# A graph kernel's softmax round: laps of six units in place of seven, with a tail of four

## The diff under test

The softmax round's laps become six units, five gathered and the last picked. There are 32 laps (192 units) and then a tail of four gathered units, where there were 28 laps of seven. The picks per lap stay 49, spread over the first five units as before. The gather buffer has ten unit slots in place of twelve, and so 20 row slots in place of 24 in the first stage. ScalarE copies the picked unit's logits one unit ahead instead of two. VectorE, in the unit before the picked one, runs the back and the preparation of the next lap's indices (L1329) first and the front after; in the picked unit it writes three one-hot tiles of the next lap before the back and the rest after it. The message bank of a gathered unit is chosen by its place in the lap. The gathers' release by TensorE's transposes and the waits are renumbered for the new laps; the host's arrays of source indices are laid out by the new laps (left out below).

```diff
--- before.py
+++ after.py
@@ -30,11 +30,12 @@
 NP = NT * P
 K = 4
 UE = P * K
-LAP = 7
+LAP = 6
 LAPS = 2
 TURN = LAPS * LAP
-TURNS = -(-E // (2 * UE * TURN))
+TURNS = 16
 ALL_LAPS = LAPS * TURNS
+LATE_TAIL = 4
 LAYER_LAP = 6
 LAYER_TURN = LAPS * LAYER_LAP
 LAYER_TURNS = 16
@@ -42,7 +43,7 @@
 HEAD = 2
 TAIL = 2
 HOT_LAPS = HEAD + LAYER_LAPS
-UNITS = TURN * TURNS
+UNITS = TURN * TURNS + LATE_TAIL
 assert HEAD + LAYER_TURN * LAYER_TURNS + TAIL == UNITS
 FETCHED = LAP - 1
 SLOTS = LAPS * FETCHED
@@ -59,7 +60,7 @@
 CLEARS = 32
 EARLY_CLEARS = 3
 DVE_ROWS = 25
-ROW_SLOTS = 24
+ROW_SLOTS = 20
 assert 3 * NG <= NT
 EPS_LN = 1e-5
 EPS_MSG = 1e-7
@@ -71,9 +72,9 @@
 NEAR = 2 * (UE + 1)
 AWAY = NEAR // 3 + 2
 assert NEAR % 3 == 0 and NEAR // 2 % 2 == 1
-LATE = (10, 10, 10, 10, 9, 0, 0)
+LATE = (10, 10, 10, 10, 9, 0)
 LAYER_PICKS = (8, 8, 8, 8, 8, 9)
-assert UNITS * 2 * UE >= E and LATE[-1] == 0 and sum(LATE) == LAP * LAP == NT
+assert UNITS * 2 * UE >= E and LATE[-1] == 0 and sum(LATE) == NT
 assert sum(LAYER_PICKS) == NT and (LAPS * NT) % OH_SLOTS == 0 and CREDIT > OH_SLOTS and CREDIT > TURN
 
 F32 = mybir.dt.float32
@@ -109,9 +110,7 @@
 
 def back_to(j):
 
-    if dense(j):
-        return LAP
-    return 3 if j % LAP >= 3 else 4
+    return LAP if dense(j) or j % LAP == 2 else 3
 
 
 def attr_rows(x):
@@ -294,7 +293,7 @@
             return G[:, n // 2].rearrange("p k h f -> p (k h f)")[:, n % 2 * ROW:(n % 2 + 1) * ROW].bitcast(I32)
 
         def message_bank(j):
-            return psD if dense(j) else psM[slot(j) % 3]
+            return psD if dense(j) else psM[j % LAP % 3]
 
         def update_columns(g):
             return V[:, g % 2].rearrange("p k h f -> p (k h f)")
@@ -431,7 +430,7 @@
         layer_keep_l = keep_d[:, HEAD * UE:HEAD * UE + (LAYER_LAPS + 1) * LAYER_LAP * UE].rearrange("h (l e) -> h l e", e=LAYER_LAP * UE)
         layer_rows_l = layer_rows.rearrange("(l e) -> l e", e=NEAR)
         src_l = src.rearrange("(l p k) -> l p k", p=P, k=FETCHED * 2 * K)
-        keep_next = keep_d[:, 1:1 + HALF].rearrange("h (l e) -> h l e", e=PAD)
+        keep_next = keep_d[:, 1:1 + (ALL_LAPS + 1) * PAD].rearrange("h (l e) -> h l e", e=PAD)
         rows_l = src_rows.rearrange("(l e) -> l e", e=NEAR)
         attr_u = attr.rearrange("c (u e) -> u c e", e=UE)
         start_u = start_rows[0:EP, :].rearrange("(h u p k) f -> h u p k f", h=2, p=P, k=K)
@@ -630,18 +629,19 @@
                 sp.dma_start(seam_msg[:, h, :], table[bass.ds(node, 1), :]).then_inc(seam_parts_in, 16)
 
             def turn(i, last=False):
-                for q in range(LAPS - 1 if last else LAPS):
+                for q in range(LAPS):
                     v = i * TURN + q * LAP
                     sp.wait_ge(s_ready, done(v + LAYERS * UNITS))
                     load_keep(i * LAPS + (q + 1), 1 - q)
+                    if last and q == LAPS - 1:
+                        continue
                     sp.wait_ge(away_ready, i * LAPS + (LAYERS * HOT_LAPS + q + 2))
                     sp.sem_inc(sp_turn, 1)
                     load_near(i * LAPS + (q + 1))
-                    if not last:
-                        g = slot(q * LAP + FETCHED - 1)
-                        sp.wait_ge(gathered[g], i * 128 + fetched_late(g))
-                        sp.sem_inc(sp_turn, 1)
-                        load_idx(i * LAPS + (q + 2), q)
+                    g = slot(q * LAP + FETCHED - 1)
+                    sp.wait_ge(gathered[g], i * 128 + fetched_late(g))
+                    sp.sem_inc(sp_turn, 1)
+                    load_idx(i * LAPS + (q + 2), q)
 
             with sp.Fori(0, TURNS - 1) as i:
                 turn(i)
@@ -743,12 +743,17 @@
                 round_edges(l)
             round_edges(LAYERS - 1)
             pool.wait_ge(table_stored, 16 * NG * (LAYERS + 1))
+            def late_fetch(i, j):
+                q = j // LAP
+                fetch(i * TURN + (j + LAYERS * UNITS), TURN, i * 16 + ((LAYERS * (LAYER_TURNS + 1 - q) + q) * 16 + 16), q,
+                      slot(j), j % LAP * 2 * K)
+
             with pool.Fori(0, TURNS) as i:
                 for j in range(TURN):
                     if not dense(j):
-                        q = j // LAP
-                        fetch(i * TURN + (j + LAYERS * UNITS), TURN, i * 16 + ((LAYERS * (LAYER_TURNS + 1 - q) + q) * 16 + 16), q,
-                              slot(j), j % LAP * 2 * K)
+                        late_fetch(i, j)
+            for j in range(LATE_TAIL):
+                late_fetch(TURNS, j)
             W = (LAYERS + 1) * UNITS
             for r in range(2):
                 pool.wait_ge(s_stored[r], 32 * (1 + W // 2))
@@ -939,10 +944,12 @@
                 for h in range(2):
                     act.dma_start(numden_u[h, v], So[:, r, h * K * 2 * D:(h + 1) * K * 2 * D]).then_inc(s_stored[r], 16)
 
-            def turn(i, first=False, last=False):
+            def turn(i, first=False):
                 for j in range(TURN):
                     middle(i, j)
-                    if not (last and j >= TURN - 2):
+                    if dense(j + 1):
+                        front(*after(i, j))
+                    if not dense(j + 2):
                         front(*after(*after(i, j)))
                     if not (first and j == 0):
                         back(*ahead(i, j))
@@ -950,10 +957,14 @@
             front(0, 0)
             front(0, 1)
             turn(0, first=True)
-            with act.Fori(1, TURNS - 1) as i:
+            with act.Fori(1, TURNS) as i:
                 turn(i)
-            turn(TURNS - 1, last=True)
-            back(TURNS - 1, TURN - 1)
+            for j in range(LATE_TAIL):
+                middle(TURNS, j)
+                if j + 2 < LATE_TAIL:
+                    front(TURNS, j + 2)
+                back(*ahead(TURNS, j))
+            back(TURNS, LATE_TAIL - 1)
             act.wait_ge(seam_diff, 1)
             nc.scalar.activation(seam_f, seam_max, ACT.Exp).then_inc(seam_exp, 1)
             for g, (c0, n) in enumerate(GROUPS):
@@ -1152,20 +1163,20 @@
                 for a in late_steps(x):
                     pick(q, a, oh_ready, (i * LAPS + q) * NT + (LATE_HOTS + a + 1))
 
-            def back(i, j):
+            def back(i, j, in_tail=False):
                 w, r = i * TURN + j + LAYERS * UNITS, j % 2
                 pe.wait_ge(s_ready, done(w))
                 pe.wait_ge(so_ready, freed(w, 1))
                 for tile, bank in ((sT, psS[0]), (afill, psV[0])):
                     for k in range(K):
                         ins = pe.transpose(bank[:, k * P:(k + 1) * P], by_k(tile[:, r, :], k), ident[:, :])
-                        if j % LAP == LAP - 3 and tile is sT and k == 0:
+                        if j % LAP == LAP - 4 and tile is sT and k == 0 and not in_tail:
                             ins.then_inc(b_ready, 1)
                 ins.then_inc(s_turned, 1)
 
-            def turn(i, first=False, last=False):
+            def turn(i, first=False):
                 for j in range(TURN):
-                    if not dense(j + 2) and not (last and j >= TURN - 2):
+                    if not dense(j + 2):
                         front(*after(*after(i, j)))
                     picks(i, j)
                     if not (first and j == 0):
@@ -1175,10 +1186,13 @@
             front(0, 0)
             front(0, 1)
             turn(0, first=True)
-            with pe.Fori(1, TURNS - 1) as i:
+            with pe.Fori(1, TURNS) as i:
                 turn(i)
-            turn(TURNS - 1, last=True)
-            back(TURNS - 1, TURN - 1)
+            for j in range(LATE_TAIL):
+                if j + 2 < LATE_TAIL:
+                    front(TURNS, j + 2)
+                back(*ahead(TURNS, j), in_tail=j > 0)
+            back(TURNS, LATE_TAIL - 1, in_tail=True)
 
             pe.wait_ge(mlp_loaded, 80)
             def last_product(g):
@@ -1532,20 +1546,31 @@
                 dve.wait_ge(den_ready, done(v))
                 dve.wait_ge(s_ready, done(w))
 
-            def late_hot(i, j):
+            def late_hot(i, j, some=slice(None)):
 
                 q, x = j // LAP, j % LAP
-                for a in late_steps(x):
+                for a in late_steps(x)[some]:
                     hot(i * LAPS + (LAYERS * HOT_LAPS + q), q, a, late=True)
 
             def turn(i, last=False):
                 for j in range(TURN):
-                    if not (last and j == TURN - 1):
+                    ends = last and j // LAP == LAPS - 1
+                    if dense(j + 1):
+                        back(i, j)
+                        if not ends:
+                            spread(i * LAPS + (LAYERS * HOT_LAPS + j // LAP + 1), 1 - j // LAP, late=True)
+                        front(*after(i, j))
+                    elif dense(j):
+                        front(*after(i, j))
+                        if not ends:
+                            late_hot(*after(i, j), slice(0, 3))
+                        back(i, j)
+                        if not ends:
```

(26 more changed lines are left out.)

## What the kernel has to compute

```python
msg = relu(x[src]) + EPS               # 200000 x 64
logits = msg * t
seg_max = segment_max(logits, dst)
e = exp(logits - seg_max[dst])
denom = segment_sum(e, dst)
w = e / denom[dst]
agg = segment_sum(msg * w, dst)
out = agg + x
h = relu(out @ W1 + b1)
return h @ W2 + b2
```

## Where the time went without the edit

| | before |
|---|---|
| median of the runs | 7389.1 us |
| the profiled execution, its own time | 7388.43 us |
| its span in the trace | 7386.4 us |
| TensorE busy | 6334.9 us (86%) |
| VectorE busy | 6398.1 us (87%) |
| ScalarE busy | 2938.5 us (40%) |
| GpSimd busy | 5423.0 us (73%) |

### Its profile

The page is one execution under the profiler, slowest core; times in us unless marked ns, Lnnn a source line. Parts: engine busy times, 40 slices in busy tenths (PEclk is TensorE's granted clock), DMA queues, the critical chain, the costliest instruction groups (busy, mean ns, idle before and its releaser), DMA issues. The chain is left out here.

```text
span 7386.4 us, 157168 instructions
## 1 busy us (share of the span) xinstructions
PE 6334.9 (86%) x49135; PEld 3554.4 (48%) x49135; DVE 6398.1 (87%) x9424; ACT 2938.5 (40%) x4203; POOL 5423.0 (73%) x5636
## 2 busy tenths in 40 slices
PE   2999999999799999999789999999967777777776
PEld 2555555555455555555445555555534444444444
DVE  5899999999599999999779999999977888888886
ACT  2333333334234333343334333433324554545453
POOL 3777777777677777777677777777767777777774
PEclk9999999999799999999889999999968888888886
DMA  9344444444244444444334444444423444444442
GB/s 360 93 116 117 117 113 117 119 113 114 57 115 120 113 116 119 115 112 119 93 77 117 116 119 115 113 118 116 116 67 114 133 133 133 134 132 134 129 134 85
DMA packets 1183261, 885.54 MB, mean 120 GB/s; under 512 B 803667, under 2 KB 956310, under 8 KB 1182806
## 3 DMA queue, kind: packets, MB, share of 16 engines
q1 hardware_dynamic: 747782, 381.93, 18.8%
q0 software_dynamic: 180848, 191.17, 12.3%
q10 hardware_dynamic: 254304, 308.44, 11.9%
HBM read 506.58 MB, written 374.35 MB: 119 GB/s over the span
## 5 line engine op out<-in xcount | busy, mean ns | idle before, releaser
L700 POOL DMA_INDIRECT G<-table,idx x5232 | 4997.5, 955 | 1617.8 <-issue 1611.1
L1026 PE MATMUL psN<-oh,pieces 128*64 128x512 bf16 x36456 | 4227.1, 389 | 31.2 <-DVE big L1525 15.8
L1337 DVE TENSOR_SCALAR oh<-away 128x1026 bf16<-128x1026 int16 (+1 forms) x5765 | 3234.5, 623 | 124.8 <-PE psN L1026 35.4
L1026 PEld LDWEIGHTS psN<-oh,pieces 128*64 128x64 bf16 x36456 | 2068.9, 112 | 1953.7 <-issue 209.3
L819 ACT ACTIVATE psN<-pre 128x512 f32<-128x512 f32 x588 | 353.8, 602 | 2757.4 <-DVE pre L1378 2665.8
L1384 DVE TENSOR_TENSOR_SCAN sT<-keep,sT,psN 128x512 f32<-128x512 uint8 x588 | 747.4, 1271 | 51.2 <-ACT psN L819 47.4
L1369 DVE TENSOR_TENSOR_SCAN afill<-keep,afill,psV 128x512 f32<-128x512 uint8 x588 | 747.8, 1272 | 21.4 <-PE psV L1049 16.8
L807 ACT ACTIVATE oh<-apart 128x1026 bf16<-128x1026 bf16 x613 | 650.8, 1062 | 279.0 <-PE psB L1026 156.2
L803 ACT ACTIVATE apart<-away,lane_minus 128x1026 bf16<-128x1026 int16 x613 | 696.2, 1136 | 73.2 <-DVE away L1329 69.0
L1057 PE MATMUL psB<-At,wc 32*128 32x512 f32 x984 | 366.7, 684 | 327.7 <-DMA At<-attr 246.2
L1035 PE MATMUL psS<-ident,sT 128*128 128x128 f32 x2364 | 414.5, 301 | 133.8 <-DVE sT L1384 133.8
(11 more groups left out here) (155 smaller groups left out, 4240.3 us busy)
## 6 DMA issues: line engine op xcount, KB each, us to landing
V<-start_rows SPq DMA_DIRECT2D x1176, 128.0 KB
sums<-So ACTq DMA_DIRECT2D x1176, 128.0 KB
numden<-So ACTq DMA_DIRECT2D x392, 256.0 KB
G<-table,idx POOLq DMA_INDIRECT x5232
near<-layer_rows SPq DMA_DIRECT2D x103, 513.0 KB
start_rows<-So SPq DMA_DIRECT2D x32, 1617.0 KB, 13.8
maxima<-big ACTq DMA_DIRECT2D x196, 256.0 KB
keep<-keep_d SPq DMA_DIRECT2D x198, 192.0 KB
```

The source lines that it names most:

```text
L700: pool.indirect_dma_start(out=G[:, g, k, h, :], out_offset=None, in_=table, in_offset=bass.IndirectOffsetOnAxis(ap=idx[:, q, c + 2 * k + h ...
L1026: ins = pe.matmul(bank[D * h:D * h + D, :], pieces[:, a, s, :], oh[:, n, h, 0:UE], start=(bank is psD and a == 0 and s == 0), stop=False, ...
L1337: ts(hot_rows(oh_at(q, a), late), away_rows(q, late), float(a), None, ALU.is_equal).then_inc(oh_ready, 1)
```

## Measured

Slower: a run takes 1.4% more time than it did.

| | before | after |
|---|---|---|
| median of the runs | 7389.4 us | 7489.06 us (7483.41 to 7493.31) |
| ratio to before, 95% interval | | 1.0139 (1.0127 to 1.0151) |
| the profiled execution, its own time | 7388.43 us | 7483.41 us |
| span | 7386.4 us | 7481.6 us |
| TensorE / VectorE busy | 6334.9 / 6398.1 us | 6452.8 / 6467.6 us |

The account below looks back on a forecast made before the run. GpSimd's gathers (51.5 us a lap), closely followed by TensorE and VectorE, were taken as the bound; 32 laps of 52.3 us plus a 32 us tail gave 1706 us against 1731 us, so 7364 us, range 7345 to 7415 us.

Parts of the forecast that it names:

- GpSimd sets the pace before: Softmax round of the kernel before: gathers at 1.288 us each bound it, 48 a lap, 61.8 us, 28 laps about 1731 us.
- The 51.5 us for 40 gathers: GpSimd in the new lap of six units: 40 gathers instead of 48 need 51.5 us.
- From the engines' separate sums to the lap: New softmax lap: three engines come within 3 us of each other, small waits add up, lap put at 52.3 us.
- VectorE's new lap as 48.7 us: VectorE's work in the new lap: 6 units of 5.16 us plus 17.8 us, 48.7 us.
- TensorE as 44.5 us outside the gap between the picks of two laps and 6.7 us in it: TensorE's new lap: picks and outside transposes 44.5 us, chain from last pick to next first 6.7 us, together 51.2 us.
- The tail as about 32 us: End of the softmax round, after the 32 laps: about 32 us.
- The case for a slower kernel: Chain through the picked unit stretches the lap to 54 us, 7418 us in all; chance of slower by over 0.2%: 0.22.
- A second unit without picks would absorb that chain: Around the picked unit: logits come one unit ahead, with no second pickless unit to absorb the chain; lap 54 us.

## Looking back

### Why the prediction was wrong

**The main cause.** With 49 picks in six units instead of seven, a lap was held at 56.4 us by VectorE's work together with a ring of waits through TensorE and ScalarE, and not by GpSimd's gathers, which need 51.5 us (40 at the 1.288 us each that they took in the kernel before). One side is VectorE: it works 344.7 us of 400, 48.6 us a lap, and stands for 7.8 us, 5.4 us of that until ScalarE is ready, around the picked unit. The other is a ring in which TensorE's picks of a unit stand ahead of its transposes of the unit before, ScalarE's copies behind these, its exponentials behind the copies, VectorE's multiply behind the exponentials, and TensorE's next transposes of gathered rows and next picks behind the multiply. Lightening VectorE alone (half of each one-hot) took 2.0 us off the lap, and its waits for the exponentials rose from 29.5 to 61.2 us in 400 us. Lightening TensorE alone (two of three bf16 pieces) took 0.85 us off, and TensorE's waits for VectorE's multiply rose from 28.7 to 70.6 us. Both together took off 5.5 us, down to the gathers' pace of 50.9 us a lap; that kernel took 77.4 us less than the kernel before. So these are two limits of nearly equal length, and what one side saves alone is mostly spent waiting for the other.

Between the first and the last of the once-per-lap index preparations there are 30 laps of 56.4 us, 1692 us, where there were 26 of 61.9 us, 1610 us: 81.8 us of the 95.2 us by which the traced span grew. The other 13.4 us lie behind the last preparation (183.2 us to the end of the span instead of 169.8 us). Eleven units lie there instead of nine, so the tail of four is no extra loss.

**How much is work and how much is waiting.** VectorE's busy time over the whole span grew by 6467.6 - 6398.1 = 69.5 us, close to the 74 us that 196 more one-hots of 0.36 us and four more preparations of 0.75 us come to; its idle time grew by 95.2 - 69.5 = 25.7 us. The gathers' slack was meant to pay for the work, but VectorE stands 7.8 us in a lap of six, nearly the 8.4 us of a lap of seven: then in a lap that the gathers stretched anyway, now in a lap that nothing else holds up. Changing only the order of operations, in three places on ScalarE and VectorE and with no work taken away, brought the kernel to 7390.98 us, 5.8 us above the kernel before (ratio 1.0008, interval 0.9999 to 1.0018) instead of 99.7 us. TensorE's clock doesn't explain the loss: its granted clock in 6200 to 6600 us was 0.90, and 0.87 in the kernel before.

**Step by step.**

- GpSimd sets the pace before: it fits the runs. Its gathers filled the stretch at 1.288 us each, and taking every wait on the picks' sums out of the laps of seven moved nothing (ratio 1.0001). The 51.5 us for 40 gathers is about right too (50.9 us where they were the limit again); the lap of the changed kernel never came down to it.
- From the engines' separate sums to the lap: this is the step that failed. The prediction set 51.5 us of gathers, 51.2 us of TensorE and 48.7 us of VectorE side by side, and let the lap be 52.3 us, 0.8 us above the longest, for small waits. Measured was 56.4 us, 4.9 us above it. Over 32 laps the missing 4.1 us are 131 us; the difference between forecast and result, 25 us gained against 99.7 us lost, is 125 us. The overlap was wrong and not the work: the engines wait for each other within the lap, and the order of the changed kernel made these waits long.
- VectorE's new lap as 48.7 us: right as work (48.6 us measured), wrong as a length, since the 7.8 us of standing were left out. The kernel before already stood for 8.4 us a lap, and 48.7 + 8.4 would have come near 56.4 us, but only by luck: in a lap that the gathers stretch, the standing is whatever the work leaves over. With the same work of 48.4 to 48.7 us a lap, VectorE stood 4.9 us after the three changes of order and 13.7 us with the picks in four units.
- TensorE as 44.5 us outside the gap between the picks of two laps and 6.7 us in it: the first was about right as a length (56.4 us less the gap of 11 to 12 us), though part of that length is waiting; the gap was too short by 4.5 us or more. The chain left out that ScalarE has one bank for the logits, so that the next unit's are copied only after the subtraction (VectorE waited 1.3 us), and that the exponentials stand behind two copies and their stores (1.6 us). But the chain through the picked unit's bank isn't the cause: with every wait on the picks' sums removed and all their work kept, the gap was 9.2 and 9.9 us in two laps and the kernel took 7495.89 us, as long as with them.
- The tail as about 32 us: if all 32 laps were of the mean length, the spans leave about 24 us for it (an estimate: 95.2 + 28 x 61.9 - 32 x 56.4), so this term had a small error the other way.
- The case for a slower kernel, a chain through the picked unit that stretches the lap to 54 us: the right place, but too small, and with the wrong mechanism, the picks' end instead of ScalarE's order.
- A second unit without picks would absorb that chain, as the prediction had it: all 49 picks in the first four units made the kernel 184 us slower than the changed kernel. 13 picks in a row hold up the transposes of the unit before, and VectorE waited up to 7.0 us for the exponentials behind them.

Still open: how much of the loss the new order of ScalarE and VectorE itself costs or saves against the old one on the laps of six. The kernel written for this was not run: by a slip it had VectorE's back of the unit before the picked one twice, and in it VectorE would have read a PSUM bank while TensorE wrote it. Open too is what either limit comes to without the other.

### What to carry to other kernels

When a change takes work off the engine that sets the pace, the next lap is not the longest of the other engines' busy times. Engines that feed each other within a lap add waits to it: here 0.8 us was allowed for them and 4.9 us came. The standing in the trace of the kernel before is no measure of these waits; follow the order of operations on each engine around the unit that differs from the others. An in-order engine with little work (ScalarE, 47% busy here) can still hold a lap: look at what stands ahead of the operation that others wait for, since changes of order alone, two on ScalarE and one on VectorE, gave back 93.9 us. If lightening one engine turns into waits for another, lighten both in one trial before a theory is given up.

### What the runs showed of the hardware

A gather took longer while VectorE wrote one-hots. In the kernel before, 6200 to 6600 us, the 199 gathers with no one-hot beside them took 0.95 us on average, and the 68 with one-hots beside them for over 80% of their time took 1.06 us. GpSimd's timeline of the kernel before, in which ten one-hots ran from 6320.55 to 6324.1 us:

```profile
6319.53 0.94 POOL L700 DMA_INDIRECT G<-table,idx  x1 [0.30 <-issue]
6320.78 1.00 POOL L700 DMA_INDIRECT G<-table,idx  x1 [0.30 <-issue]
6322.08 1.09 POOL L700 DMA_INDIRECT G<-table,idx  x1 [0.30 <-issue]
6323.48 1.09 POOL L700 DMA_INDIRECT G<-table,idx  x1 [0.30 <-issue]
6324.87 0.94 POOL L700 DMA_INDIRECT G<-table,idx  x1 [0.31 <-issue]
```

With half of each one-hot the mean gather took 0.962 us instead of 0.987 us, and with two of three pieces besides, the mean gather with its pause was 1.269 us, where it was 1.288 us in the kernel before. The Trainium skill, "SBUF — State Buffer", section "SBUF: two separate sides", says that VectorE's operations in a two-port mode and GpSimd share a port pair by an exclusive lock, and that GpSimd writes the descriptors of its DMAs through it. The trace agrees in direction, with 0.11 us for a gather on average; no run here shows the lock itself, nor that the one-hots run in such a mode.

After TensorE had stood for 4.9 us at the picked unit, its granted clock was 0.50, the level of 1.2 GHz. It was still 0.50 after 2.8 us of transposes and another 1.9 us of standing, and the next sixty pick matmuls, through which it rose again, took 7.95 us where sixty took 6.67 us at 1.00, the level of 2.4 GHz. The kernel before pays this too: its first sixty of a lap took 8.4 to 9.4 us in three laps of 6200 to 6400 us. Windows view of the kernel after:

```profile
6322.70:6329.30 6.60, 6.60 (x61) 3.35 (x60) 6.33 (x11) 3.36 (x6) 5.08 (x6) 1.00 0.45 144
...
6349.40:6352.00 2.60, 2.57 (x14) 1.13 (x16) 2.41 (x3) 1.26 (x3) 1.99 (x3) 0.50 0.25 69
```

The Trainium skill, "TensorE: Matmul & The Clock Gate", section "Part 1: The HAM clock gate (the "warmup" mystery)", describes this as a gate that throttles an idle array and that activity releases. By that the trace agrees, with 1.3 us lost on these sixty matmuls.
